# A fused MLP and LoRA layer on eight cores: thresholds spread by matmuls, other orders of work on VectorE and ScalarE, product sums stored by operand

**Profile.** One profiled execution on the slowest core, in us unless ns is written; L12 is line 12 of the kernel. 1 busy time (PEld: TensorE's weight loads), 2 busy tenths in 40 slices (PEclk: granted clock), 3 DMA queues, 4 the chain that ended last, 5 costly groups with the idle time before them and its releaser, 6 DMA issues.

```text
span 3727.1 us, 47106 instructions; the slowest of 8 cores (3711.9 to 3727.1 us)
## 1 busy us (share of the span) xinstructions
PE 3582.0 (96%) x16824; PEld 1625.3 (44%) x16824; DVE 2487.3 (67%) x3063; ACT 899.4 (24%) x1487; POOL 291.1 (8%) x441
## 2 busy tenths in 40 slices
PE   5999999999999998799999999999899999999999
PEld 3444444444444443344444444444344444444444
DVE  6775586766666678576766777676565656656665
ACT  5351156665555554100000000000000000000000
POOL 0000000000000000000000000000011111111111
PEclk8999999999999999899999999999999999999999
DMA  6753746544544456645764444444876877867854
GB/s 218 226 204 119 167 123 152 139 123 128 133 128 125 130 167 173 165 160 163 188 178 148 149 146 147 151 145 145 259 239 230 289 234 233 292 220 245 290 198 157
DMA packets 266485, 673.48 MB, mean 181 GB/s; under 512 B 108928, under 2 KB 147456, under 8 KB 246032
## 3 DMA queue, kind: packets, MB, share of 16 engines
q1 hardware_dynamic: 203680, 417.52, 38.1%
q0 software_dynamic: 62576, 252.93, 21.3%
HBM read 501.94 MB, written 162.66 MB: 178 GB/s over the span
## 4 chain that ended last, share of the span: by engine, by line
PE 78%; DVE 7%; ACT 5%; DVEq 4%; DMA 3%; issue 3%; ACTq 1%; SPq 0%; POOLq 0%; POOL 0%
PE PSA L629 44%; PE PSA L756 28%; PE PSA L712 5%; DMA BIG<-wo 3%; ACT OB L883 3%; DVE OB L1164 1%; DVEq L1284 1%; DVEq L1266 1%; DVE BIG L1349 1%; DVEq L1159 1%; ACTq L882 1%; DVE BIG L1222 1%; ACT OB L867 0%; DVE BIG L1264 0%; DVE BIG L1318 0%
## 5 line engine op out<-in xcount | busy, mean ns | idle before, releaser
L629 PE MATMUL PSA<-BIG 128*128 128x512 bf16 x9632 | 2085.1, 379 | 24.6 <-ACT OB L902 23.2
L629 PEld LDWEIGHTS PSA<-BIG 128*128 128x128 bf16 x9632 | 942.0, 98 | 1166.7 <-issue 36.2
L756 PE MATMUL PSA<-BIG 128*128 128x512 bf16 x4816 | 1052.4, 380 | 10.6 <-DMA BIG<-wo 10.6
L756 PEld LDWEIGHTS PSA<-BIG 128*128 128x128 bf16 x4816 | 471.7, 98 | 580.8 <-issue 14.1
L712 PE MATMUL PSA<-BIG 128*128 128x512 bf16 x1792 | 413.6, 392 | 65.5 <-DVE OB L1375 40.3
L883 ACT ACTIVATE OB<-OB,SC 128x1024 bf16<-128x1024 bf16 (+1 forms) x352 | 397.4, 1129 | 112.7 <-DVE OB L1086 86.5
L712 PEld LDWEIGHTS PSA<-BIG 128*128 128x128 bf16 x1792 | 177.4, 100 | 293.1 <-issue 103.3
L1296 DVE TENSOR_TENSOR OB<-PSA,OB 128x512 f32<-128x512 f32 x86 | 59.5, 691 | 322.8 <-PE PSA L629 219.8
L1164 DVE TENSOR_SCALAR_CACHE_REDUCE OB<-OB,SC 128x1024 bf16<-128x1024 bf16 (+1 forms) x176 | 220.9, 1255 | 19.7 <-issue 4.0
L941 ACT ACTIVATE OB<-PSA 128x512 f32<-128x512 f32 x64 | 38.1, 597 | 684.3 <-PE PSA L756 672.7
L910 ACT ACTIVATE OB<-PSA 128x512 f32<-128x512 f32 x86 | 50.6, 588 | 571.5 <-PE PSA L629 571.4
(11 more groups left out here) (158 smaller groups left out, 2322.3 us busy)
## 6 DMA issues: line engine op xcount, KB each, us to landing
BIG<-wgu SPq DMA_DIRECT2D x344, 512.0 KB, 4.0
BIG<-wo SPq DMA_DIRECT2D x48, 1408.0 KB, 8.7
BIG<-wo SPq DMA_DIRECT2D x64, 1024.0 KB, 5.9
yp<-OB POOLq DMA_DIRECT2D x128, 512.0 KB, 8.3
OB<-yp POOLq DMA_DIRECT2D x128, 512.0 KB, 6.5
pd<-OB POOLq DMA_DIRECT2D x43, 896.0 KB, 4.5
BIG<-pd SPq DMA_DIRECT2D x21, 1408.0 KB, 17.3
st<-OB POOLq DMA_DIRECT2D x43, 512.0 KB, 3.4
```

What stands on the lines that cost most here:

```text
L629: mm = e.matmul(gbank(i, k), src[:, 128 * kk:128 * kk + 128], XA[:, APOS[m], kk, :], start=(start and kk == 0), stop=(kk == 15), skip_grou ...
L756: mm = e.matmul(obank(v, grp, j), a[:, k, 128 * j:128 * j + 128], b[:, 512 * k:512 * k + 512], start=(start and k == 0), stop=(k == n - 1 ...
```

**Old kernel.**

| | before |
|---|---|
| time, median of 3 runs | 3745.27 us (3727.19 to 4330.51) |
| time of the profiled execution | 3728.65 us |
| span of the profiled execution, slowest core | 3727.1 us (cores 3711.9 to 3727.1) |
| granted TensorE clock, mean of the cores | 0.986 to 0.990 |
| TensorE busy | 3582.0 us, 96% |
| VectorE busy | 2487.3 us, 67% |
| ScalarE busy | 899.4 us, 24% |
| DMA | 673.48 MB, mean 181 GB/s |

**Computes.**

```python
def attn(x, w_gate, w_up, w_down):            # x: (2, 4096, 4096), I = 11008
    s = silu(einsum('bsh,ih->bsi', x, w_gate))
    k = int(0.5 * I)
    _, idx = top_k(-abs(s), k)                # in each row, the half with the smallest |s| ...
    s = s with s[row, idx] = 0.0              # ... is set to zero
    s = s * einsum('bsh,ih->bsi', x, w_up)
    return einsum('bsi,hi->bsh', s, w_down)

def ffn(x, W, b, A, Bm, Wr):                  # 4 experts of rank 8
    gates = softmax(einsum('bsi,ei->bse', x, Wr))
    lora = einsum('bse,bseo->bso', gates * 2.0, (x A) Bm)
    return einsum('bsi,oi->bso', x, W) + b + lora

xn = layernorm(x)
y = x + attn(xn, w_gate, w_up, w_down) + ffn(xn, W, b, A, Bm, Wr)
```

**Patch.**

- The thresholds came to all partitions by two DMAs over HBM (thd). Now VectorE multiplies the identity with the thresholds of 128 rows at a time (diagonals), TensorE multiplies a matrix of ones with these inside the last w unit (spread_thresholds), and VectorE copies the result to THB (thresholds).
- In a w unit, VectorE makes S4 of the next unit after the EW sum that product 6 waits for, and not before it; the sums in yw are reordered, and a new semaphore (s_wde) frees EW.
- Counting in the second W stage is done by VectorE in w units 8, 10 and 12 and by ScalarE in 9, 11 and 13; before, both did it in units 8 to 11. The thresholds are worked out in unit 14, before at the start of unit 12.
- In the gate units an item begins every 5 gaps, before every 4, and still fills 4; ScalarE does its second gap before the wait for T3.
- Product sums lie in HBM by block of units and operand, so that load_a reads one long row a partition; the output stage asks for B11 before operands 2 and 3.
- At the beginning VectorE copies two of each tile's four transposed quarters, ScalarE two; before, one and three. The sums 7 and 6 of x for the first half come after S3 of unit 0.

```diff
+W_GAPS_DVE = {0: (129, 130, 131), 2: (132, 133, 134, 135), 4: (136, 137, 138, 139)}
+W_GAPS_ACT = {1: (129, 130, 131), 3: (132, 133, 134, 135), 5: (136, 137, 138, 139)}
...
-        out.append(max(ready, out[-1] + 4) if out else GAP_COUNT)
+        out.append(max(ready, out[-1] + (5 if g < 9 else 4)) if out else GAP_COUNT)
...
-    pdd = nc.dram_tensor("pd", [NCP, 128, 7 * 512], BF16, kind="Internal").ap()
+    pdd = nc.dram_tensor("pd", [len(KBN), 7, 128, 512 * KBN[0]], BF16, kind="Internal").ap()
...
-                e.dma_start(out=aout(NOP * kb, m),
-                            in_=pdd[c0:c0 + n, :, 512 * i:512 * i + 512].rearrange("c p t -> p c t")
+                e.dma_start(out=aout(NOP * kb, m).rearrange("p k t -> p (k t)"), in_=pdd[kb, i, :, 0:512 * KBN[kb]]
                             ).then_inc(s_al[i], 16)
...
-            for m in (4, 5, 2, 3):
+            for m in (4, 5):
                 e.wait_ge(s_pr, 7 * (NU - 1) + D_FREE[m])
                 load_a(0, m)
-                if m == 3:
-                    load_ob(0, B11)
+            e.wait_ge(s_pr, 7 * (NU - 1) + 4)
+            load_ob(0, B11)
+            load_a(0, 2)
+            load_a(0, 3)
...
-            e.wait_ge(s_thr, 1)
-            with nc.allow_non_contiguous_dma(reason="one threshold a row"):
-                e.dma_start(out=thd.rearrange("(j p) -> p j", p=128), in_=THB8).then_inc(s_thd, 16)
-            e.wait_ge(s_thd, 16)
-            e.dma_start(out=THB, in_=thd.rearrange("(o n) -> o n", o=1).broadcast_to([128, TCORE])).then_inc(s_thb, 16)
...
-                e.dma_start(out=pdd[c], in_=PS[c % 2].rearrange("p m t -> p (m t)")).then_inc(s_pst[c % 2], 16)
+                kb, k = divmod(c, KBN[0])
+                e.dma_start(out=pdd[kb, :, :, 512 * k:512 * k + 512].rearrange("m p t -> p m t"), in_=PS[c % 2]
+                            ).then_inc(s_pst[c % 2], 16)
...
+            def spread_thresholds():
+
+                e.wait_ge(s_dg, 1)
+                for c in range(8):
+                    mm = e.matmul(bank(5 + c // 4)[:, 128 * (c % 4):128 * (c % 4) + 128], ONES[:],
+                                  JNKD[:, 128 * c:128 * c + 128], start=True, stop=True)
+                mm.then_inc(s_thm, 1)
...
+                    if w == NW - 1 and p == 3:
+                        spread_thresholds()
...
                 gap(3 * i)
+                gap(3 * i + 1)
                 if i >= 2:
                     e.wait_ge(s_sp[i % 2], 16 * (i // 2))
                 e.wait_ge(s_f7, i + 1)
...
                 e.activation(out=SS[i % 2][:, 0, :], in_=T3[i % 2], func=AF.Silu).then_inc(s_s0, 1)
-                gap(3 * i + 1)
                 y2(i)
...
                     if b:
-                        for i in range(3):
-                            gap(n + i)
+                        for n in W_GAPS_ACT.get(v, ()):
+                            gap(n)
                         return
...
-                x_out(t, 2)
...
+            def diagonals():
+
+                e.drain()
+                for c in range(8):
+                    mm = e.tensor_scalar(out=JNKD[:, 128 * c:128 * c + 128], in0=IDENT[:], scalar1=THR[:, c:c + 1],
+                                         scalar2=None, op0=ALU.mult)
+                mm.then_inc(s_dg, 1)
+
+            def thresholds():
+
+                e.wait_ge(s_thm, 1)
+                for t in range(2):
+                    e.tensor_copy(out=THB[:, 512 * t:512 * t + 512], in_=bank(5 + t)).then_inc(s_tho, 1)
...
-                if b and v == 4:
-                    threshold()
                 e.wait_ge(s_wl[b][slot[B11]], n[B11])
                 e.wait_ge(s_wl[b][slot[B01]], n[B01])
...
+                if w == 0:
+                    for m in (7, 6):
+                        x_sum(0, m)
+                        x_sum(1, m)
...
-                if b:
-                    gap(g)
+                for n in gaps[:2]:
+                    gap(n)
+                if w == NW - 2:
+                    threshold()
...
-                e.wait_ge(s_wp, 14 * w + 8)
+                    e.drain()
+                    e.tensor_tensor(out=yw["11"], in0=yw["11"], in1=yw["01"], op=ALU.add)
+                    e.drain()
+                    e.tensor_tensor(out=yw["11"], in0=yw["11"], in1=yw["10"], op=ALU.subtract)
+                for j in range(2):
+                    e.wait_ge(s_wp, 14 * w + 8 + j + 1)
+                    e.tensor_tensor(out=EW[j], in0=wbank(w, 0, j), in1=EW[j], op=ALU.add).then_inc(s_w1, 1)
+                if kb:
+                    e.drain()
+                    for j in range(2):
+                        e.tensor_tensor(out=yw["00"][:, j, :], in0=yw["00"][:, j, :], in1=EW[j], op=ALU.add)
                 if w == NVW - 1:
                     ahead(0)
                 elif w == NW - 1:
...
                     w_s4(w + 1)
                 if kb:
                     e.drain()
-                    e.tensor_tensor(out=yw["11"], in0=yw["11"], in1=yw["01"], op=ALU.add)
-                    e.drain()
-                    e.tensor_tensor(out=yw["11"], in0=yw["11"], in1=yw["10"], op=ALU.subtract)
-                for j in range(2):
-                    e.wait_ge(s_wp, 14 * w + 8 + j + 1)
-                    e.tensor_tensor(out=EW[j], in0=wbank(w, 0, j), in1=EW[j], op=ALU.add).then_inc(s_w1, 1)
-                if b:
-                    gap(g + 1)
...
                     for j in range(2):
+                        mm = e.tensor_tensor(out=yw["11"][:, j, :], in0=yw["11"][:, j, :], in1=EW[j], op=ALU.add)
+                    mm.then_inc(s_wde, 1)
...
-                if b:
-                    gap(g + 2)
-                elif v == 4:
+                for n in gaps[2:]:
+                    gap(n)
+                if w == NW - 2:
+                    diagonals()
+                if not b and v == 4:
                     x_sums(2)
```

More of the change, by code:

```diff
@@ L146, in build_nc @@
     std = nc.dram_tensor("st", [NCP, 128, 2048], BF16, kind="Internal").ap()
-    pdd = nc.dram_tensor("pd", [NCP, 128, 7 * 512], BF16, kind="Internal").ap()
+    pdd = nc.dram_tensor("pd", [len(KBN), 7, 128, 512 * KBN[0]], BF16, kind="Internal").ap()
     ypd = nc.dram_tensor("yp", [TCORE, H], F32, kind="Internal").ap()
-    thd = nc.dram_tensor("thd", [TCORE], BF16, kind="Internal").ap()
     with ExitStack() as ctx:
@@ L154, in build_nc @@
         IDENT = ctx.enter_context(nc.sbuf_tensor("IDENT", [128, 128], BF16))
+        ONES = ctx.enter_context(nc.sbuf_tensor("ONES", [128, 128], BF16))
         CT = ctx.enter_context(nc.sbuf_tensor("CT", [128, 576], F32))
@@ L220, in build_nc @@
         MEAN, TMID, NTM, C8, IND, OFF, THR = (SC[:, 328 + 8 * i:336 + 8 * i] for i in range(7))
-        THB8 = SC[:, 384:388].bitcast(BF16)
         BST = LNS[:, 0:48].rearrange("p (a b) -> p a b", b=6)
@@ L247, in build_nc @@
                  "s_sa", "s_sb", "s_pr", "s_y1", "s_q", "s_y2", "s_fy", "s_fz", "s_fx", "s_f7", "s_f6", "s_s0", "s_r",
-                 "s_sil", "s_ab", "s_bm", "s_ba", "s_th", "s_ac", "s_dc", "s_thr", "s_thd", "s_thb", "s_p",
+                 "s_sil", "s_ab", "s_bm", "s_ba", "s_th", "s_ac", "s_dc", "s_dg", "s_thm", "s_tho", "s_p",
                  "s_ps", "s_s3", "s_s7", "s_s1", "s_s6", "s_s4", "s_ls", "s_dp", "s_dy1", "s_dq", "s_dy2", "s_do10",
@@ L256, in build_nc @@
          s_sa, s_sb, s_pr, s_y1, s_q, s_y2, s_fy, s_fz, s_fx, s_f7, s_f6, s_s0, s_r,
-         s_sil, s_ab, s_bm, s_ba, s_th, s_ac, s_dc, s_thr, s_thd, s_thb, s_p,
+         s_sil, s_ab, s_bm, s_ba, s_th, s_ac, s_dc, s_dg, s_thm, s_tho, s_p,
          s_ps, s_s3, s_s7, s_s1, s_s6, s_s4, s_ls, s_dp, s_dy1, s_dq, s_dy2, s_do10,
@@ L260, in build_nc @@
          s_wd2, s_wa3, s_wd3, s_w1, s_wa7, s_wd7, s_wa6, s_wd6, s_ws4, s_ws3, s_ws7,
-         s_ws1, s_ws6) = (S[n] for n in names)
+         s_ws1, s_ws6, s_wde) = (S[n] for n in names)
         s_x = [ctx.enter_context(nc.semaphore(f"s_x{i}")) for i in range(4 + 2 * NTILE)]
@@ L285, in evicted @@
             if t >= 4:
-                e.wait_ge(s_xea, 12 + 4 * (t - 4) + q + 1)
-            elif q < 3:
-                e.wait_ge(s_xea, 3 * t + q + 1)
+                e.wait_ge(s_xea, 8 + 4 * (t - 4) + q + 1)
+            elif q < 2:
+                e.wait_ge(s_xea, 2 * t + q + 1)
             else:
-                e.wait_ge(s_xed, t + 1)
+                e.wait_ge(s_xed, 2 * t + q - 1)
         def ct_total(k):
@@ L385, in load_a @@
             def load_a(kb, m):
-                c0, n = KB0[kb], KBN[kb]
                 i = APOS[m]
-                e.dma_start(out=aout(NOP * kb, m),
-                            in_=pdd[c0:c0 + n, :, 512 * i:512 * i + 512].rearrange("c p t -> p c t")
+                e.dma_start(out=aout(NOP * kb, m).rearrange("p k t -> p (k t)"), in_=pdd[kb, i, :, 0:512 * KBN[kb]]
                             ).then_inc(s_al[i], 16)
@@ L639, in unit @@
                 use_bank(i, 1)
+                if i == NCP + 1:
+                    e.wait_ge(s_tho, 2)
                 if i == NCP:
```

(60 more changed lines are left out.)

**After the run.** Faster: a run takes 2.4% less time than it did.

The changed kernel takes 3640.3 us (median; 3639.8 to 3640.6), the kernel before on the same chip 3725.6 to 3745.3 us. The ratio is 0.9756, with a 95% interval of 0.9719 to 0.9794: faster by 2.4%. In all figures here executions in which the chip had slowed one die are left out.

The account below looks back on a forecast made before the run. TensorE was taken to bound the kernel, busy for 3582.0 of 3727.1 us, so only its waits and slow clock could return. The terms 32 + 6 + 17 + 9 + 3 + 13 = 80 us gave 3648 us, range 3610 to 3700.

Parts of the forecast that it names:

- 32 us back from the wait for the EW sum: W units, line 1375: making the next unit's S4 after the sum returns 32 of TensorE's 40.3 us of waits.
- the load of 18.89 us beside the thresholds' DMA: Within the 32 us: a weight load, usually 7.01 us, landed during the single-element DMA that matmuls replace.
- 6 us from the 8.0 us of line 1347: W units: most of this 8.0 us wait goes, 6 us, since VectorE no longer starts a unit with the thresholds.
- 17 us in the gate units: Line 902: sparser counting, and counting before T3's wait, return 17 of TensorE's 23.2 us waiting for ScalarE's copy.
- 9 us at the start of the output stage: The 10.6 us wait for wo falls to 2 us through earlier B11 and long-row reads of product sums: 9 us.
- 3 us at the beginning: Start of the kernel: one copy a tile less on ScalarE gives about 3 us.
- 13 us from the clock: Both W stages: TensorE's clock, falling around waits to 0.83 in one 50 us stretch, recovers an estimated 13 us.
- The strongest way to the other side: Second W stage keeps most waits and its slow clock, since thresholds precede sum and S4 and counting is bunched: about 3690 us.

**Why the prediction was right, and where its steps were not.**

3648 us were foretold, in a range of 3610 to 3700, and 3640 came; the foretold sum was 80 us, the stages give 87.7. What held was the frame: the change leaves TensorE's own work as it is, so the gain is its waits and the slow clock behind them. The up units, where it had no waits, took 1039.5 us both times. By stage the terms came near: 51 us foretold for the two W stages (waits 32 and 6, clock 13) and 61.1 measured, 17 and 18.8 in the gate units, 9 and 6.9 in the output units, 3 and 0.9 at the beginning. Inside the W stages the split was wrong, as the steps below show, so the nearness of the total there is in part luck.

The main cause of the outcome is that the thresholds, 2 KB, no longer go over HBM by DMA: some 25 of the 87.7 us, beside 22.5 for the order of S4 and the EW sum, 18.8 in the gate units and 12.6 for the place of the counting. The kernel before sent its 1024 thresholds to HBM one element of two bytes at a time, and then spread the row by a second DMA; the longest loads of the next weights, in flight with these, took 18 to 36 us in place of 5 to 8. The kernel before with the thresholds spread by matmuls and nothing else changed spends 25.6 us less in the second W stage; the changed kernel with the first of the two added, read by nobody, spends 24.5 us more there and takes 3662.9 us. What the second DMA cost by itself, and whether the delay came from a core's own DMA or from those of other cores, stays open.

The steps of the prediction:

- *32 us back from the wait for the EW sum, the largest wait, by making S4 after it; part of it the load of 18.89 us beside the thresholds' DMA.* The wait fell from 40.3 to 0.8 us, but the sum that joins product 4 in odd units now waits 13.7 us (2.9 before), so 28.7 us came back there on the slowest cores. With S4 put ahead of the sum again, the two W stages took 9.3 and 13.2 us longer, 22.5 us together. Beside that the DMA was mis-sized: it was counted within the 32 us, from one load of 18.89 us on the slowest core, where TensorE's longest wait was 14.2 us; on core 0 the same wait was 30.0 us. It was worth about 25 us, clock included.
- *6 us from the 8.0 us of line 1347, the sum that product 3 waits for, since VectorE no longer starts a unit with the thresholds.* The wait went, but for another reason, so this term came true by luck. It stood on cores 3, 5 and 7 alone, where VectorE paused 7.0, 11.0 and 9.4 us ahead of the cast of the thresholds. With the chain left at the start of the unit and only the DMAs replaced (the cast goes with them) it was 2.2 us at most. What moving the counting and the chain did bring is 12.6 us, spread over several waits of at most 3.6 us: with both put back into the changed kernel the stage took 218.3 in place of 205.7 us.
- *17 us in the gate units, by counting in four of five gaps and by ScalarE's order.* The size was right, 18.8 us. TensorE's wait for ScalarE's copy fell from 23.2 to 6.7 us. But putting one edit back lost nothing: with an item every 4 gaps again the units took 1051.6 us, with ScalarE's old order 1052.1 us, against 1070.4 us before. Both put back at once was not tried, so that either is enough is argued only.
- *9 us at the start of the output stage.* 6.9 us came. The wait for wo of 10.6 us is gone, and a wait of 5.0 us for VectorE, which had itself waited for wo, stands in its place. Whether the earlier B11 or the long rows of the product sums did it was not tried.
- *3 us at the beginning.* 0.9 us came. ScalarE has one copy a tile less, but then waits 1.05 us for TensorE ahead of its first copy. A tile still follows the last after 8.5 us.
- *13 us from the clock.* The second W stage alone rose from 0.91 to 0.99 of full speed, and its TensorE busy time fell by 9.7 us. The first W stage's busy time fell too, by 6.7 us: 16.4 us in all, so the size was about right.
- *The strongest way to the other side, a threshold chain with its 6.93 us stall in the last unit but one and the counting bunched.* The chain ran there in 4 us without a stall, and on the slowest core no wait in the W stages exceeded 2.2 us (3.7 us on any core).

The Trainium skill, "DMA: Bandwidth & Descriptors", section "Queues, rings and completion order", says that each DMA engine takes turns, packet by packet, between the queues that have work for it, so that queues share engines; its "Rules for kernel authors" say that a non-contiguous last dimension becomes one descriptor an element. In the run with the first DMA added, the thresholds went out on GpSimd's queue and the weights on SyncE's, and the load of 29.73 us took as long as the DMA of 29.9 us beside it, which would fit the sharing. It is not shown to be the reason: on core 3 of the kernel before, a load issued 10 us before this core's own thresholds left took 32.7 us. How many descriptors there were, no run here shows.

**What to carry to other kernels.**

Look for small, scattered DMAs beside the loads that the critical engine needs: their cost stands under the load's name, not their own. Read the wait in question on all cores; the core with the longest span showed half of it here. When one engine holds up another in many short waits, put the sum that someone waits for ahead of the work that itself waits for a load, and test each edit alone, since two of them may each be enough.

**What the runs showed of the hardware.**

2 KB in single elements of two bytes took 19.6 to 36.1 us to land on the six cores of the kernel before that show it, and 14.6 to 34.8 us when added to the changed one, while 1 MB of weights usually lands in 5 to 8 us. Two of the cores of the kernel before had a load of weights late by 25 us or more that was issued over 10 us before their own such DMA.

On three cores of the kernel before, VectorE stood still between two tiny instructions that nothing separates but a drain (start us, us, instruction, and the idle time before it in brackets; core 3):

```profile
1482.15 0.17 DVE L1206 TENSOR_SCALAR SC<-SC 128x8 int32<-128x8 int32 x1 [0.45 <-issue]
...
1489.30 0.17 DVE L1209 CAST SC<-SC 128x8 bf16<-128x8 f32 x1 [6.97 <-issue]
```

Five cores had no such pause, nor had any core of the kernel before with matmuls for the thresholds, nor of the changed kernel with the cast and the DMA added. On core 3 it fell into the 10 us in which the core's DMA moved only 14 GB/s, and core 7's pause of 9.4 us into 10 us at 49 GB/s; whether one made the other is not shown, and its cause is open.

With items every 4 gaps, cores 4 and 5, and no others, ran some 160 us of the gate units at a granted clock of 0.81. In the first stretch below, on core 5, TensorE was busy throughout and did 592 matmuls; core 0, in the second, did 720:

```profile
520.00:675.00 155.00, 155.00 (x592) 64.17 (x590) 104.54 (x153) 98.97 (x165) 5.83 (x9) 0.81 0.63 139
```

```profile
520.00:675.00 155.00, 155.00 (x720) 70.14 (x719) 121.51 (x174) 113.04 (x188) 5.88 (x9) 1.00 0.68 159
```

From 500 to 600 us TensorE was idle for 6.4 us on core 5 and for 5.9 on core 0. The same two cores ran at 0.81 for as long, at about the same place, in the kernel before with matmuls for the thresholds. What set them apart is open.
